# First layer: the experts' products are weighted on VectorE from PSUM, two experts late, with blocks written out and router logits a block early

### What is the reference?

```python
gates = jnp.einsum('bsd,ed->bse', x, gate_w)
scores = jax.nn.sigmoid(gates.astype(jnp.float32))
...
selected = selected / selected.sum(axis=-1, keepdims=True)
selected = selected * ROUTE_SCALE
...
combine = jnp.einsum('bske,bsk->bse', onehot, selected)
hg = jnp.einsum('bsd,eid->bsei', x, w_gate)
hu = jnp.einsum('bsd,eid->bsei', x, w_up)
h = jax.nn.silu(hg) * hu
ye = jnp.einsum('bsei,edi->bsed', h, w_down)
y = jnp.einsum('bsed,bse->bsd', ye, combine).astype(x.dtype)
```

### What does the change do?

`c_all`, its copies on ScalarE and the products on GpSimd are taken out. VectorE multiplies `hid_raw` by bank 7 itself, for all 16 experts, in the order: gated product of expert k, weighting of expert k-2. TensorE's order is gate k, up k, spread k-2, down k-3. The router logits of block b+1 are made at the end of block b, into free columns of bank 3. The last product of queries, keys and values of the next block moves ahead of the transposes of the update. VectorE's update of x moves into the next block. The loops over blocks in the first and the third layer are written out, and the last block leaves out the preparation of a next one.

```diff
+            def scaled(b, k):
+
+                dve.wait_ge(s["c_ps"].sem, s["c_ps"].now(b, k))
+                dve.wait_ge(s["hid_raw"].sem, s["hid_raw"].now(b, k + 1))
+                if k >= 2:
+                    dve.wait_ge(s["dn"].sem, s["dn"].now(b, k - 1))
+                else:
+                    dve.wait_ge(s["dn"].sem, s["dn"].before(b, NE))
+                dve.tensor_tensor(hid[:, k % 2, :], hid_raw[:, k % 4, :], bank[7][:, :], ALU.mult)\
+                    .then_inc(s["hid"].sem, 1)
...
 # VectorE, body of a block
+                choose()
                 linear_vector_phi(dve, s, m, b, 0, bank)
-                choose()
                 linear_vector_phi(dve, s, m, b, 1, bank)
+                linear_vector_u(dve, s, m, b, 0)
+                chosen_experts()
                 raw(b, 1)
                 combine()
+                if b:
+                    new_x(b - 1)
                 linear_vector_phi(dve, s, m, b, 2, bank)
                 linear_vector_phi(dve, s, m, b, 3, bank)
-                linear_vector_u(dve, s, m, b, 0)
                 raw(b, 2)
                 weights_lower()
                 linear_vector_u(dve, s, m, b, 1)
...
+                for k in range(3, NE):
+                    raw(b, k)
+                    scaled(b, k - 2)
+                    if k == 4:
+                        sums(0)
+                    if k == 5:
+                        divide(0)
+                        linear_vector_u(dve, s, m, b, 2)
+                    if k == 6:
+                        sums(1)
+                    if k == 7:
+                        divide(1)
+                        linear_vector_u(dve, s, m, b, 3)
+                    if k == 8 and b < B - 1:
+                        prep_vector_stats(dve, s, m, b + 1)
+                    if k == 9:
+                        sums(2)
+                    if k == 10:
+                        divide(2)
+                        if b < B - 1:
+                            prep_vector_xn(dve, s, m, b + 1)
...
 # ScalarE, body of a block
                 act.preload_act_table_set(EXP_LN)
-                linear_scalar(act, s, m, b, 0, bank)
-
                 act.wait_ge(s["lg_ps"].sem, s["lg_ps"].now(b, 1))
                 act.activation(lg_exp[:, :, :],
-                               bank[7][:, 0:NB * E16].rearrange("p (i e) -> p i e", i=NB),
+                               bank[3][:, 3 * D:3 * D + NB * E16].rearrange("p (i e) -> p i e", i=NB),
                                ACT.Exp, scale=-1.0).then_inc(s["lg_exp"].sem, 1)
-                for i in range(1, NB):
+                for i in range(NB):
                     linear_scalar(act, s, m, b, i, bank)
...
 # TensorE, experts
+                for k in range(3, NE):
                     gate(b, k, u)
...
                     up(b, k, u)
+                    select_weights(k - 2)
+                    down(k - 3)
+                    if k == 4:
+                        pe.wait_ge(s["x_new"].sem, s["x_new"].before(b, 1))
+                        sums(0)
+                    if k == 6:
+                        sums(1)
+                    if k == 9:
+                        sums(2)
...
 # TensorE, end of a block
+                    queries_keys_values(b + 1, 0)
+                    logits(b + 1)
+                    pe.wait_ge(s["s_t"].sem, s["s_t"].now(b, 1))
+                    queries_keys_values(b + 1, 1)
+                    queries_keys_values(b + 1, 2)
+                    pe.wait_ge(s["gate"].sem, s["gate"].now(b, 1))
+                    queries_keys_values(b + 1, 3)
...
-            with pe.Fori(0, B // 2) as it:
-                body(2 * it, 0)
-                body(2 * it + 1, 1)
+            for b in range(B):
+                body(b, b % 2)
```

More of the change, by code:

```diff
@@ L1250 @@
 UB = UW // 3
-BY_VECTOR = (1, 2, 3, 4, 5, 6, 7, 8, 16)
-BY_GPSIMD = (9, 10, 11, 12, 13, 14, 15)
 LIN = dict(qkv_ps=NB, e_qk=NB, v_one=NB, e_min=NB, phi=NB, u=NB, u_hi=NB, u_lo=NB, s_ps=NB, w=NB, num=NB,
@@ L1463, in linear_moe_layer @@
         silu = sb("silu", [P, 2, T], F32)
-        c_all = sb("c_all", [P, 2, T], F32)
         hid_raw = sb("hid_raw", [P, 4, T], F32)
@@ L1467, in linear_moe_layer @@
         s = signals(sems, layer, **PREP, **LIN, lg_ps=1, lg_exp=1, route=16, c_scaled=1, cT_ps=1,
-                    c_hi=1, c_lo=1, gate_ps=NE, up=NE, silu=NE, c_ps=E16, c_all=E16, hid_raw=NE,
-                    hid=len(BY_VECTOR), hid_p=len(BY_GPSIMD), dn=NE, updT=1)
+                    c_hi=1, c_lo=1, gate_ps=NE, up=NE, silu=NE, c_ps=E16, hid_raw=NE, hid=E16, dn=NE,
+                    updT=1)
         setup = sems.new(f"setup_{layer}")
@@ L1479, in linear_moe_layer @@
         N_SMALL = 16 * len(small)
[L1481 to L1498, removed]
         block = ctx.enter_context(nc.Block())
@@ L1542, in body @@
                     linear_u_lo(pool, s, m, b, i)
-                prep_gpsimd(pool, s, m, b + 1)
-                for k in BY_GPSIMD:
-                    scaled(pool, b, k)
+                if b < B - 1:
+                    prep_gpsimd(pool, s, m, b + 1)
                 pool.wait_ge(s["gate"].sem, s["gate"].now(b, 1))
@@ L1550, in body @@
                     .then_inc(s["upd"].sem, 1)
-            with pool.Fori(0, B) as b:
+            for b in range(B):
                 body(b)
@@ L1610, in body @@
                     .then_inc(s["c_hi"].sem, 1)
[L1611 to L1623, removed]
+                for k in range(3, NE):
                     gate_silu(b, k)
-                    weights(k)
-                    if k == 11:
+                    if k == 11 and b < B - 1:
                         prep_scalar(act, s, m, b + 1, bank[3], "xnT")
@@ L1635, in body @@
                 act.activation(m["s_t"][:, :], bank[0][:, :], ACT.Copy).then_inc(s["s_t"].sem, 1)
-                gate_silu(b + 1, 0)
+                if b < B - 1:
+                    gate_silu(b + 1, 0)
                 act.wait_ge(s["dn"].sem, s["dn"].now(b, NE))
@@ L1640, in body @@
                     .then_inc(s["gate"].sem, 1)
-            with act.Fori(0, B // 2) as it:
-                body(2 * it, 0)
-                body(2 * it + 1, 1)
+            for b in range(B):
+                body(b, b % 2)
         @block.vector
@@ L1673, in raw @@
                 elif k >= 5:
-                    wait_hid(dve, b, k - 4)
+                    dve.wait_ge(s["hid"].sem, s["hid"].now(b, k - 4))
                 out = hid_raw[:, k % 4, :] if k else hid[:, 0, :]
@@ L1677, in raw, with new_x @@
                     .then_inc(s["hid_raw"].sem, 1)
+            def scaled(b, k):
[7 more added lines that the diff above has]
+                    .then_inc(s["hid"].sem, 1)
+            def new_x(b):
+                dve.wait_ge(s["updT"].sem, s["updT"].now(b, 1))
+                xb = g["x"][:, b * NB:(b + 1) * NB, :]
+                dve.tensor_tensor(xb, xb, bank[2][:, :].rearrange("p (i d) -> p i d", i=NB),
+                                  ALU.add).then_inc(s["x_new"].sem, 1)
             raw(0, 0)
@@ L1703, in choose, with chosen_experts @@
                         done(dve.max(top[:, i, :], biased[:, i, :]))
+                def chosen_experts():
                     route(7)
@@ L1752, in body @@
                 linear_vector_u(dve, s, m, b, 1)
[L1753 to L1793, removed]
@@ L1795, in _ @@
-            with dve.Fori(0, B // 2) as it:
-                body(2 * it, 0)
-                body(2 * it + 1, 1)
+                for k in range(3, NE):
[17 more added lines that the diff above has]
+                        divide(2)
+                        if b < B - 1:
+                            prep_vector_xn(dve, s, m, b + 1)
+                    if k == 12:
+                        sums(3)
+                    if k == 13:
+                        divide(3)
+                    if k == 14 and b < B - 1:
+                        tokens_lo(b + 1, 1 - u)
@@ L1799, in _ @@
+                scaled(b, NE - 2)
+                scaled(b, NE - 1)
+                if b < B - 1:
+                    raw(b + 1, 0)
+            for b in range(B):
+                body(b, b % 2)
+            new_x(B - 1)
         @block.tensor
@@ L1823, in queries_keys_values, with logits @@
                           m["wqkv"][:, :], start=True, stop=True).then_inc(s["qkv_ps"].sem, 1)
+            def logits(b):
+                for i in range(NB):
+                    last = pe.matmul(bank[3][:, 3 * D + i * E16:3 * D + (i + 1) * E16],
+                                     m["xnT"][:, i * P:(i + 1) * P], wr[:, :],
+                                     start=True, stop=True, skip_group_check=True)
+                last.then_inc(s["lg_ps"].sem, 1)
             prep_tensor(pe, s, m, 0, bank[3])
@@ L1831, in _ @@
             pe.wait_ge(s["xnT"].sem, s["xnT"].now(0, 1))
-            for i in range(3):
+            queries_keys_values(0, 0)
+            logits(0)
+            for i in range(1, NB):
                 queries_keys_values(0, i)
@@ L1843, in down @@
```

(81 more changed lines are left out.)

### What did one profiled run look like?

The page is one execution under the profiler, slowest core; times in us unless marked ns, Lnnn a source line. Parts: engine busy times, 40 slices in busy tenths (PEclk is TensorE's granted clock), DMA queues, the critical chain, the costliest instruction groups (busy, mean ns, idle before and its releaser), DMA issues. The chain is left out here.

```text
span 2475.0 us, 47606 instructions
## 1 busy us (share of the span) xinstructions
PE 2055.3 (83%) x12728; PEld 1514.9 (61%) x12729; DVE 1736.6 (70%) x4625; ACT 1077.3 (44%) x2213; POOL 1231.7 (50%) x1285
## 2 busy tenths in 40 slices
PE   3898888898589999999954777785799999998994
PEld 2555555555466666668953556564566666666994
DVE  5777776677677777764456686776888888886444
ACT  3333333333145666665542332322354455454663
POOL 2344443344355655653553343343487777775444
PEclk9998999899589999999986787785899999999997
DMA  7200000000110000002230000001100000000223
GB/s 247 91 1 0 0 0 0 0 0 0 47 43 13 12 10 12 12 13 69 74 110 15 0 0 0 0 0 56 39 12 11 10 10 8 10 10 26 72 70 128
DMA packets 43206, 76.27 MB, mean 31 GB/s; under 512 B 8966, under 2 KB 32646, under 8 KB 42118
## 3 DMA queue, kind: packets, MB, share of 16 engines
q1 hardware_dynamic: 29644, 52.97, 6.4%
q0 software_dynamic: 9216, 19.94, 2.4%
q10 hardware_dynamic: 4224, 2.10, 0.3%
HBM read 52.96 MB, written 35.00 MB: 36 GB/s over the span
## 5 line engine op out<-in xcount | busy, mean ns | idle before, releaser
L842 DVE CUSTOM_DVE_ANT_0 psum<-psum,causal_q 128x512 f32<-128x512 f32 (+3 forms) x1024 | 472.9, 521 | 79.5 <-PE psum L1059 74.8
L578 ACT ACTIVATE probs<-psum 128x384 f32<-128x384 f32 (+1 forms) x768 | 348.1, 526 | 197.6 <-PE psum L1083 195.9
L448 POOL TENSOR_SCALAR qm<-q,head_mask 16x512 fp32r<-16x512 f32 x256 | 177.7, 705 | 269.5 <-PE psum L1083 186.3
L1059 PE MATMUL psum<-k,qm 96*128 96x256 f32 (+2 forms) x1024 | 249.9, 350 | 54.4 <-DVE neg_max L842 33.1
L509 POOL DMA_INDIRECT y_rows<-probs,to_row x160 | 155.4, 971 | 189.4 <-ACT probs L647 162.4
L1059 PEld LDWEIGHTS psum<-k,qm 96*128 96x128 f32 x1024 | 171.1, 192 | 113.8 <-issue 29.0
L1083 PE MATMUL psum<-qm,k 128*128 128x256 f32 (+2 forms) x1024 | 228.4, 345 | 0.0
L439 POOL TENSOR_SCALAR qm<-q,head_mask 96x512 fp32r<-96x512 f32 x256 | 188.6, 739 | 73.7 <-DVE q L810 66.8
L1103 PE MATMUL psum<-probs,vs 128*32 128x128 f32 (+3 forms) x2048 | 191.0, 446 | 3.9 <-DVE probs L852 3.3
L1308 POOL TENSOR_SCALAR u_hi<-u 128x1152 fp32r<-128x1152 f32 x64 | 84.7, 1324 | 214.1 <-DVE u L1334 212.7
L163 PE MATMUL psum<-xnT_hi,wup_hi 128*128 128x512 f32 x274 | 149.8, 547 | 43.4 <-issue 16.6
(11 more groups left out here) (271 smaller groups left out, 4916.2 us busy)
## 6 DMA issues: line engine op xcount, KB each, us to landing
xs<-sorted SPq DMA_DIRECT2D x84, 144.0 KB
probs<-y_rows SPq DMA_DIRECT2D x32, 256.0 KB, 4.0
wup<-l_wup SPq DMA_DIRECT2D x2, 2048.0 KB, 7.7
wdn<-l_wdn SPq DMA_DIRECT2D x2, 2048.0 KB, 7.8
y_rows<-probs,to_row POOLq DMA_INDIRECT x160, 2.2
stage<-l_wup SPq DMA_DIRECT2D x17, 128.0 KB, 2.3
x_res<-L_attn_x ACTq DMA_DIRECT2D x8, 256.0 KB, 6.8
sorted<-tok,place POOLq DMA_INDIRECT x128, 2.4
```

The lines of the kernel that those rows point to most:

```text
L448: pool.tensor_scalar(qm[96:112, h % QM, :], q4[96:112, gr, :].bitcast(F32), g["head_mask"][96:112, h:h + 1], 1.0, ALU.mult, ALU.mult).then ...
L578: act.activation(probs[:, h % RH, at:at + n], bank[c][:, lo:lo + n], ACT.Exp, scale=float(HD) ** -0.5).then_inc(s["probs"].sem, 1)
L842: dve.tensor_tensor_reduce(src[:, lo:lo + n], src[:, lo:lo + n], g["causal_q"][:, T - n:T], -1.0, 3e38, ALU.add, ALU.min, neg_max[:, h // ...
L1059: last = pe.matmul(out[:, lo:lo + n], qm[0:96, h % QM, i * P:(i + 1) * P], k4[0:96, gr, 0:n], start=lo == 0, stop=True, skip_group_check=True)
```

### How fast was the old version?

| | before |
|---|---|
| time, median of 3 (lowest to highest) | 2470.39 us (2468.84 to 2475.57) |
| profiled execution: time, span | 2476.94 us, 2475.0 us |
| TensorE matmul busy | 2055.3 us (83%) |
| VectorE busy | 1736.6 us (70%) |
| ScalarE busy | 1077.3 us (44%) |
| GpSimd busy | 1231.7 us (50%) |
| mean granted TensorE clock | 0.909 |
| update of x in the first layer, first and last start | 112.5 and 624.4 us |
| update of x in the third layer, first and last start | 1374.7 and 1681.5 us |

### What did the forecast say?

In the first layer TensorE sets the pace, with 64.5 us of work in a 73.1 us block. The terms, 8 x (3 + 1.6 + 1) = 45, plus 4 and 2, make 51 us; predicted 2423 us, range 2392 to 2446.

### Faster or slower?

Run time went down by 2.3%.

| | before | after |
|---|---|---|
| time, median of 4 (lowest to highest) | 2471.59 us (2468.84 to 2475.57) | 2411.78 us (2407.39 to 2424.27) |
| profiled execution: time, span | 2476.94 us, 2475.0 us | 2424.27 us, 2422.5 us |
| update of x in the first layer, last start | 624.4 us | 562.8 us |
| update of x in the third layer, first and last start | 1374.7 and 1681.5 us | 1315.1 and 1620.8 us |
| from there to the end of the span | 793.5 us | 801.7 us |

The ratio is 0.977, with a 95% interval of 0.9742 to 0.9798: 60 us faster. The profiled execution of after is the slowest of its four, which is why the spans differ by 52.5 us only. The first layer alone gave 61.6 us; the third gave 1.1, and the fourth took 8.2 us more.

The account below looks back on a forecast made before the run.

Parts of the forecast that it names:

- The weighting: First layer, experts 4 to 10: with products two experts late TensorE should wait less, 3 us a block.
- the slow clock: First layer: TensorE's slow clock after idling (granted 0.95), named with its 8.6 us idle as what the change can win.
- VectorE's products become shorter: VectorE's weighted products in a block: 16 x 0.69 = 11.0 us, one operand read from PSUM, replace 13.2.
- The block start: ScalarE no longer idles 1.28 us for logits; the up product partly covers a 2.37 us weights wait: 1.6 us a block.
- Written-out blocks: Constant wait values spare register instructions ahead of weight loads: 1 us a block in the first layer, about 0.5 in the third.
- The third layer: Blocks of the third layer written out: about 0.5 us a block from spared register instructions, 4 us in the sum.
- 2 us for the last blocks' preparation: Last block of the first and third layers drops the next block's preparation: 2 us in all.
- The strongest way to the other side: Single bank 7: spreading products wait for VectorE, 0.5 us in each of 16 handovers; 2490 us; slower by over 0.3%: 0.04.

### Why was the prediction right, and which of its steps were not?

The time, 2411.8 us, lies in the range forecast, 11 us below the figure of 2423. Part of that is luck: the gain from the weighting was forecast at less than half its size, and the gain forecast for the start of a block turned out a loss. In the first layer, forecast to give about 45 us, the two misses left 61.6 us.

The main cause of the gain is that VectorE weights the experts' products two experts late and reads the weights straight from PSUM, so that TensorE's weight loads wait 1.9 us a block for the weighted products in place of 8.4, and TensorE no longer falls to its slow clock in the middle of a block. With this part alone, loops and block start as before, the kernel took 2414.2 us beside 2475.6, the whole of the gain. The experts' stretch of a block, from the lower half of the weights (`c_t`) to the product for the update (`upd`), took 60.5 us before the change; with this part alone all eight take 52.6 to 52.9 us.

**The weighting, taken as 3 us a block: the mechanism was right, the size was not; it measured 7.4** (59.2 us over eight blocks, about 1.7 of them from the preparation that the last block leaves out; 7.6 with the weighting alone). Two things make it larger. First, the order carries most of it. With the late order kept but the copy to SBUF back on ScalarE, so that both operands lie in SBUF, the stretch took 55.0 us, 5.5 less than before; the read from PSUM brings the other 2.2, and without it the kernel took 2433.7 us, 22 above the change. The read from PSUM needs the order: in the old order it made the kernel 12 us slower, since TensorE waited 12.7 us a block for VectorE to free bank 7; with the product two experts late that wait is 1.2 us. Second, the clock: a wait of TensorE inside the stretch could cost more than itself. In the old order with the blocks written out, equal instructions took 59.7 us at a mean granted clock of 0.94 and 56.2 at 1.00. So of the 7.7 us between 60.5 and 52.8, 3.5 are the clock (59.7 less 56.2), about 3.4 are waits at full clock (56.2 less 52.8), and 0.8 is what the stretch in the loop took above the written-out one at about the same clock, which no run explains. The prediction had named the slow clock as something to be won and left it out of the sum. What no run separates is the part of GpSimd's seven products, for which TensorE's weight loads waited 2.8 us a block before: every run that changed the order also gave them to VectorE.

**VectorE's products become shorter, 16 x 0.69 = 11.0 us in place of 13.2: right**, 10.9 us measured. The reason given, that products of two SBUF tiles are long where GpSimd works, holds: two of them took 4.42 us beside `u_hi` and `u_lo`, and ended 0.5 us after those. One effect was not forecast: two of the four products `o` of a block had taken 1.35 us beside GpSimd's own weighting products. With those gone all four take 0.39 us, and the mean fell from 888 to 390 ns.

**The block start, from `upd` of the block before to `c_t`, taken as a gain of 1.6 us a block: wrong.** Where no jump of the loop lies in it, it grew from 11.3 to 12.2 us. ScalarE no longer waits 1.28 us for the logits (0.24 us, in the block after), and TensorE's wait for the lower half of the weights is gone, as forecast. But the change moved `u` of the first tile ahead of the combine weights, GpSimd's `u_lo` follows at once, and it now holds `c_raw`, a product of 128 x 64 elements, for 2.20 us where it took 0.21; TensorE waits 2.09 us for the weights, at a later point, and its clock fell to the 1.2 GHz level in or after five of these seven waits. Moving `u` back behind the combine weights shortened the start to 11.0 us and held the next `u` instead (2.70 us for 1.36), with no time won. Without the early logits and the new block start the kernel, otherwise written out and in the new order, took 2386.1 us: this part of the change makes the first layer 8.5 us longer.

**Written-out blocks, taken as 1 us a block in the first layer for spared register instructions: the size came out near, the reason was wrong.** TensorE's weight loads wait for issue as they did: the two largest groups of such waits, at the gate and up products, are 2.7 and 2.2 us in a block before, 2.4 and 2.4 after. What went is the jump back of the loop, 3.2 to 3.5 us three times, 9.9 us in all, out of the block starts. The grown starts gave most of it back (12.2 in place of 11.2 us, and 1.2 us more ahead of the first block's experts, 8.2 us in all), which is why the first layer ends at 563.8 us with the weighting alone and at 562.8 with the whole change. Written out alone, the old kernel gained 40 us, since there the blocks also met the slow clock less often and the fourth layer ran 16 us shorter. On top of the new order it brings 28 us (2414.2 to 2386.1 us): 9.5 us in the first layer, about the 8 forecast, and most of the rest in the fourth (775.2 us for 792.6).

**The third layer, 0.5 us a block, and 2 us for the last blocks' preparation: not confirmed for the third layer**, which gave 1.1 us of 306.8 between its first and last update. That is less than it varies by with equal code: 306.8, 301.2 and 303.6 us in three kernels that loop over it as before, 305.7 and 300.2 in two that have it as after the change. The last stretch of experts in the first layer, which leaves out the preparation, took 51.1 us against 52.8, so that this term was about right there.

**The strongest way to the other side** was that each of 16 handovers of bank 7 costs TensorE 0.5 us. That is what the old order showed: nine waits, 12.7 us. The two experts of distance are what kept it away.

*What stays open.* The fourth layer, whose code the change leaves alone, took 793.5 us from the last update of the third in the profile before and 801.7 after the change. With the loops kept and the weighting changed it took 793.7 us in the old order and 792.6 in the new. In the two kernels that were written out with the block start as before it took 777.5 and 775.2 us, but in the two others that are written out and have the new block start or nearly so, 798.2 (copy to SBUF put back) and 793.2 (`u` moved back). So writing out is not enough to make it short. Its attention blocks run in a loop, and in the slower kernels ScalarE and GpSimd wait longer for TensorE there. This view of waits covers the first 550 us of that layer, before the change and then with the blocks written out and nothing else changed:

```profile
ACT q L549 <- PE psum L1032: 87.4, 32, 16.2
POOL qm L448 <- PE psum L1083: 39.9, 6, 8.2
```

```profile
ACT q L549 <- PE psum L1032: 59.9, 29, 16.2
POOL qm L448 <- PE psum L1083: 20.8, 6, 3.5
```

That the place of the loop's code in the program matters there is a guess; no run isolated it. So a difference of some 20 us between whole kernels, such as the 26 us by which the kernel without the early logits and the new block start beats the change, can't be given to a part of the change by its total time, and sums of single gains do not close. The times of the stretches in the first layer do not depend on this.

### What carries over to other kernels?

Taking a copy out between TensorE and VectorE makes the bank itself the handover: here it paid only with the reader scheduled far enough behind, two experts, that its other work (2.7 us prefix sums) seldom stands between the bank and TensorE. Most of the gain came from this distance and less from the shorter product. Price a wait of TensorE with what the clock does after it, from stretches of the same instructions at both clocks. When a product for GpSimd is moved earlier, look at which VectorE instruction with two SBUF operands now falls beside GpSimd's work: here one of 128 x 64 elements ahead of the combine weights was held for 2.0 us.

### What did the runs show of the hardware that was not expected?

- A VectorE product of only 128 x 64 elements took 2.20 us beside GpSimd's `u_lo` of 2.64 us, and 0.21 us without it.
- A hardware loop's jump back cost 3.2 to 3.5 us of a 75 us step on this path, with VectorE standing for 2.52 and 1.04 us.
- A layer with unchanged code took between 775.2 and 801.7 us, depending on edits in the layers ahead of it. Writing out two earlier loops and nothing else took 16 us off it; in other written-out kernels it stayed long.
- The granted clock was 0.71 in the mean over 3.5 us that begin in a TensorE wait of 1.89 us, in the middle of a dense stretch. The same wait did not always lower it: with the blocks written out, one stretch that holds a wait of 1.90 us at the same place kept a clock of 1.00.
